# Moving the g product of a row block to VectorE, straight from PSUM

## The diff under test

ScalarE no longer copies the four banks into `row`. VectorE waits for each bank itself and writes the product of bank and g into `row`. It does this after the low halves of the first two pieces of the next row block, where it multiplied in place after the third; ScalarE now makes the high halves of all four pieces one after the other. The last row block was already done this way, and stays as it was.

```diff
--- before.py
+++ after.py
@@ -551,18 +551,9 @@
                 nc.scalar.activation(listed[0:SLOT, b, HI, :], listed_f[0:SLOT, b, :], ACT.Copy, scale=A_SCALE) \
                     .then_inc(listed_hi, 1)
 
-            def evacuate_row(v):
-                if not (isinstance(v, int) and v == 0):
-                    act.wait_ge(row_used, v)
-                for c in range(CH):
-                    act.wait_ge(tile_ready, v * CH + (c + 1))
-                    nc.scalar.copy(row[:, bass.ts(c, CW)], banks[c][:, :]).then_inc(tile_evac, 1)
-
             def unit(v, after_first=True):
-                for b in range(UNIT - 1):
+                for b in range(UNIT):
                     split_listed(v + 1, b)
-                evacuate_row(v)
-                split_listed(v + 1, UNIT - 1)
                 if after_first:
                     deviation0(v - 1)
 
@@ -863,8 +854,11 @@
             def scale_row(v):
 
                 i = row_block_of(v, units)
+                for c in range(CH):
+                    dve.wait_ge(tile_ready, v * CH + (c + 1))
+                    nc.vector.tensor_tensor(row[:, bass.ts(c, CW)], banks[c][:, :], g_bc[:, bass.ts(c, CW)],
+                                            ALU.mult).then_inc(tile_evac, 1)
                 dve.wait_ge(tile_evac, v * CH + 2 * CH)
-                link(nc.vector.tensor_tensor(row[:, :], row[:, :], g_bc[:, :], ALU.mult))
                 own = bass.ds(i * P, P)
                 step.done(nc.vector.scalar_tensor_tensor(row[:, own], ident[:, :], q_col[:, bass.ds(i, 1)],
                                                          row[:, own], ALU.mult, ALU.add))
@@ -907,10 +901,11 @@
                                                ALU.mult, ALU.subtract).then_inc(x1_ready, 1)
 
             def unit(v, after_first=True):
-                for b in range(UNIT - 1):
+                for b in range(UNIT // 2):
                     split_listed(v + 1, b)
                 scale_row(v)
-                split_listed(v + 1, UNIT - 1)
+                for b in range(UNIT // 2, UNIT):
+                    split_listed(v + 1, b)
                 step.settle_apart()
                 select(v)
                 if after_first:
@@ -920,7 +915,7 @@
             dve.wait_ge(g_ready, CH)
             unit(0, after_first=False)
             with dve.Fori(1, more * KB + (KB - 1)) as v:
-                step.enter(v - 1, 11)
+                step.enter(v - 1, 10)
                 unit(v)
                 step.leave(more * KB + (KB - 2))
```

## What the kernel has to compute

```python
S = _laplacian(A)             # A * dinv[:, None] * dinv[None, :]
S = _poly(S, theta)           # I + t0*S + t1*S@S,  t = sigmoid(theta)
S = _laplacian(S)
rank = argsort(argsort(-S))   # along a row
S = where(rank < 4, S, 0)
x = (S @ x) @ W.T + b
```

## Baseline

| | before |
|---|---|
| time, median of 3 | 592.74 us (586.19 to 592.77) |
| profiled execution, its own time | 589.65 us |
| its span | 587.5 us |
| PE, DVE, ACT, POOL busy | 424.5, 389.7, 213.2, 217.3 us |
| mean granted TensorE clock | 0.785 |
| DMA over the span | 115.34 MB, mean 196 GB/s |

### One profiled run, no edit

One profiled execution on the slowest core, in us unless ns is written; L12 is line 12 of the kernel. 1 busy time (PEld: TensorE's weight loads), 2 busy tenths in 40 slices (PEclk: granted clock), 3 DMA queues, 4 the chain that ended last, 5 costly groups with the idle time before them and its releaser, 6 DMA issues.

```text
span 587.5 us, 14329 instructions
## 1 busy us (share of the span) xinstructions
PE 424.5 (72%) x5420; PEld 283.8 (48%) x5420; DVE 389.7 (66%) x802; ACT 213.2 (36%) x380; POOL 217.3 (37%) x224
## 2 busy tenths in 40 slices
PE   2845455552968478899979888978888993497783
PEld 2834444452968233344434444434444442397683
DVE  3767777878779733467765657756666776656765
ACT  5758788886456621211212221112222110110112
POOL 0000000002004214777867778677877735000000
PEclk9665555555555568899979899899999987599697
DMA  8877888984102426887668687578788720000001
GB/s 216 229 195 267 260 273 272 284 261 196 47 3 83 168 76 254 324 318 272 253 252 311 257 330 273 217 288 335 273 318 318 282 77 18 2 3 3 2 4 37
DMA packets 27566, 115.34 MB, mean 196 GB/s; under 512 B 12240, under 2 KB 12368, under 8 KB 14544
## 3 DMA queue, kind: packets, MB, share of 16 engines
q0 software_dynamic: 13312, 61.75, 27.9%
q1 hardware_dynamic: 14208, 52.89, 27.8%
HBM read 108.46 MB, written 17.83 MB: 215 GB/s over the span
## 4 chain that ended last, share of the span: by engine, by line
DVE 22%; issue 19%; POOL 16%; DMA 16%; PE 15%; ACT 7%; SPq 2%; POOLq 1%; DVEq 1%; ACTq 0%
POOL gathered L443 7%; DMA slots<-adj 7%; DMA listed_f<-adjT,picks 6%; POOL slots L429 5%; PE bank L1064 4%; PE bank L1065 3%; PE bank L1066 3%; POOL listed_f L420 3%; DVE row L790 2%; DVE slots L669 2%; DVE slots L665 2%; ACT row L536 2%; DMA gathered<-xw,gather_idx 2%; PE bank L1228 1%; DVE row L669 1%
## 5 line engine op out<-in xcount | busy, mean ns | idle before, releaser
L1077 PE MATMUL bank<-ident,slots 128*128 128x128 f16 x512 | 59.2, 308 | 66.4 <-ACT slots L479 50.4
L1064 PE MATMUL bank<-slots,at 128*128 128x64 f16 (+1 forms) x576 | 79.0, 226 | 36.9 <-ACT row L559 31.5
L1064 PE MATMUL bank<-slots,listed 128*128 128x512 f16 x256 | 97.5, 381 | 0.0
L1065 PE MATMUL bank<-slots,listed 128*128 128x512 f16 x256 | 97.3, 380 | 0.0
L1066 PE MATMUL bank<-slots,listed 128*128 128x512 f16 x256 | 97.1, 379 | 0.0
L1077 PEld LDWEIGHTS bank<-ident,slots 128*128 128x128 f16 x512 | 51.0, 144 | 71.3 <-ACT slots L479 44.2
L443 POOL DMA_INDIRECT gathered<-xw,gather_idx x60 | 76.3, 1271 | 24.2 <-issue 15.2
L429 POOL DMA_INDIRECT slots<-r_pairs,picks x64 | 64.5, 1008 | 40.0 <-issue 21.1
L1065 PE MATMUL bank<-slots,at 128*128 128x64 f16 (+1 forms) x576 | 79.0, 226 | 0.0
L1066 PE MATMUL bank<-slots,at 128*128 128x64 f16 (+1 forms) x576 | 78.6, 225 | 0.0
L1064 PEld LDWEIGHTS bank<-slots,at 128*128 128x128 f16 x576 | 53.9, 102 | 49.5 <-ACT row L559 36.2
(11 more groups left out here) (185 smaller groups left out, 895.6 us busy)
## 6 DMA issues: line engine op xcount, KB each, us to landing
slots<-adj SPq DMA_DIRECT2D x16, 1024.0 KB, 6.7
slots<-r_pairs SPq DMA_DIRECT2D x16, 1024.0 KB, 4.8
r_pairs<-slots SPq DMA_DIRECT2D x8, 1024.0 KB, 8.7
r_pairs<-row SPq DMA_DIRECT2D x8, 1024.0 KB, 8.6
listed_f<-adjT,picks POOLq DMA_INDIRECT x64, 3.2
slots<-r_pairs,picks POOLq DMA_INDIRECT x64, 4.5
gathered<-xw,gather_idx POOLq DMA_INDIRECT x60
g_bc<-xT SPq DMA_DIRECT2D x1, 512.0 KB, 10.9
```

The costliest lines, as they stand in the source:

```text
L1064: nc.tensor.matmul(acc, lhs_hi, rhs_hi, start=start, stop=False, skip_group_check=skip)
L1065: nc.tensor.matmul(acc, lhs_hi, rhs_lo, start=False, stop=False, skip_group_check=skip)
L1077: ins = nc.tensor.transpose(banks[t][:, :].bitcast(F16)[:, bass.ts(k, P)], nat[u][:, part, bass.ts(h * KB // 2 + k, P)], ident16[:, :])
```

## Timing with the edit

The kernel now needs 4.6% less time.

| | before | after |
|---|---|---|
| time, median | 592.75 us (586.19 to 597.42, 4 runs) | 562.85 us (559.73 to 565.04, 4 runs) |
| ratio, 95% interval | | 0.9537, 0.949 to 0.9584: faster |
| profiled execution, its span | 589.65, 587.5 us | 565.04, 563.3 us |
| PE, DVE, ACT, POOL busy | 424.5, 389.7, 213.2, 217.3 us | 415.2, 390.8, 183.8, 199.7 us |
| thirteen turns, first gather to first gather | 245.65 to 470.41 us, 17.29 us each | 242.24 to 444.27 us, 15.54 us each |

The time fell by 29.9 us. Thirteen turns account for 22.7 of the 24.6 us between the two profiled executions. The mean granted clock of the whole execution rose from 0.785 to 0.961, but that is not the gain: between 20 and 200 us it went from about 0.5 (1.2 GHz) to 1.00 (2.4 GHz), and TensorE was as busy as before, 25.08 us between 60 and 110 us in both.

The account below looks back on a forecast made before the run. GpSimd's serial issue of indirect DMAs was taken to set the pace in sixteen turns, with TensorE close behind. The sum was 592.7 - 19.3 (stalled issues) + 1.6 (given back) = 575 us, range 567 to 584.

Parts of the forecast that it names:

- 19.3 us of stalled gather issues: In sixteen turns from about 230 to 490 us: 60 gather issues, 76.3 us together, would fall to 0.95 us each.
- The turn of about 15.4 us: Expected turn length after the change, with TensorE and the DMA engines nearly full; before, two first gathers were 16.39 us apart.
- banks come free no later: Per turn, VectorE's product grows from 2.29 to about 2.5 us within its slack; bank release got no term.
- the give-back: Loss against the gain from nearly full TensorE and DMA engines and remaining low-clock turns: 1 to 2 us, 1.6 in the sum.
- The two turns of 19.7 us: Seen twice before the change, read as turns of low granted clock, which were expected to stay.
- The other side: Denser matmuls lower the clock; if half the turns became long, thirteen take 230 us, total about 598; slower by over 2%: 0.04.
- the forecast gain of 17.7 us: Whole kernel: 19.3 us of stalls removed, 1.6 us given back, from 592.7 to 575 us.

## Review

### Why the prediction was right in direction and too small

**The cause.** The stage treats one row block per turn. Two limits of nearly the same length stood in each turn, and the change removed both. One was GpSimd's serial row of twelve DMA issues: 15.3 us, and about 1.4 us more in which a gather issue stood behind VectorE's multiplication of two SBUF operands. The other was a loop through the banks of PSUM: their copies stood in program order behind the third adjacency piece, so the banks came free only when its DMA had landed, and that DMA was issued only after slots that TensorE still had to free. With the stalls removed and the copies' late place kept, eight of thirteen turns took 16.27 us on average, and five took 18.3 to 19.4 us, four of them with a fall of the granted clock. The four combinations show it (time as a ratio to the kernel before):

| | product in SBUF | product from PSUM |
|---|---|---|
| behind the third piece | 1 (kernel before) | 0.9965 |
| behind the second piece | 0.9852 | 0.9537 (the change) |

(The third piece is the third of four pieces of the adjacency that each row block fetches.) One half alone gave 0.35%, which cannot be told from nothing, the other 1.5%, and both 4.6%. Each half uncovers the other's limit. That the place acts through the landing of that piece was shown too: with the product from PSUM left behind the third piece, but all four pieces issued ahead of the waits for slots, the kernel took 565.62 us, a ratio of 0.9578.

**Right: who is held up, by what, and how much.** The prediction read 19.3 us of stalled gather issues and named the product with both operands in SBUF. After the change 19.0 us of issue time were gone. A two-input instruction of 2.29 us put back into the changed kernel brought 562.85 to 584.51 us; a one-input instruction of the same 2.29 us left it at 562.07 us. The Trainium skill, on the page "SBUF — State Buffer", section "Who interferes with whom", says that a VectorE instruction with two SBUF inputs contends with a GpSimd instruction that reads SBUF, that the order of issue decides who is blocked, and that one with at most one SBUF input, outside the 2-port modes, does not contend. The traces agree for GpSimd: 2.94 us against 0.94 us for the same issue, and in the kernel before the issue from 405.13, under way when the product began at 405.29, took 0.94 us. They do not show VectorE blocked in its turn: that product began 0.03 us after ScalarE's last copy and took its usual 2.29 us.

**Wrong: that removing the stall is by itself worth 19.3 us.** The prediction took all 19.3 us as lying on the path. With the product from PSUM left behind the third piece, the stalls were gone and the kernel took 592.0 us, the same as before (ratio 0.9965): in front of its issues for R rows (slots) GpSimd stood idle for 58.4 us instead of 40.0, and 29.3 us of them, instead of 18.5, were waits for TensorE. The turn of about 15.4 us that the prediction expected was GpSimd's own time; the loop through the banks, 16.26 us and so right under the usual turn of 16.4 to 17.4 us, was never added up.

**Wrong: the earlier release of the banks was put at nothing.** The prediction said only that "banks come free no later". They came free earlier, and this had no term in the sum. TensorE's matmuls waited 28.7 us for the copies between 236 and 480 us, in the same trace that the prediction was made from. The term cannot be priced alone: moved without the change of operand it gave 9.9 us of medians (589.92 to 579.98), and on top of that change 29 us (592.0 to 562.85), or 25 us by the ratios.

**Wrong in sign: the give-back.** The prediction took 1 to 2 us off the gain, for fuller engines and for turns of low clock that stay. The low clock went. Between 240 and 440 us the mean granted clock rose from 0.96 to 1.00. The two turns of 19.7 us became one of 17.2 us and one of ordinary length, 6.8 us of the 22.7 us that thirteen turns gained (39.4 - 17.2 - 15.4). The rest, 15.9 us, is eleven turns that went from 16.85 to 15.4 us. Nor were both long turns turns of low clock, as the prediction took them. In the one from 296.68 us the clock fell to 0.54 and GpSimd waited 3.08 us for TensorE. In the one from 367.41 us the clock fell to 0.57 too, but the turn is long by a gap of 3.35 us in front of one slots issue, behind which the trace shows no wait, and the clock was back at 1.00 before that gap. The same turn of the changed kernel, the one of 17.2 us, has such a gap of 2.17 us at a clock of 1.00. Timeline of the kernel before, and then of the changed kernel:

```profile
378.05 1.01 POOL L429 DMA_INDIRECT slots<-r_pairs,picks  x1 [3.35 <-issue]
```

```profile
358.22 1.01 POOL L429 DMA_INDIRECT slots<-r_pairs,picks  x1 [2.17 <-issue]
```

**The other side.** Denser matmuls at a lower clock, at 598 us, did not come: TensorE's busy time from 240 to 440 us rose from 174.50 to 187.75 us, and the clock rose with it.

**Left open.** What makes GpSimd's gap in that one turn, and whether a fall of the clock lengthens a turn or only comes with a long one, no run here separates. The two profiled executions differ by 24.6 us and the medians by 29.9 us, so of the 12.2 us by which the forecast gain of 17.7 us fell short, the traces show only 6.9. Executions of the kernel before vary from 586 to 597 us, the changed kernel's from 560 to 565 us. That the number of low-clock turns makes this spread would fit, but only one execution of each was traced.

### What to carry to other kernels

When a wait ends on an engine that is busy all the time, add up the next loop before pricing its removal: follow one buffer from its release to its next release, through every engine's program order, and see how far under the present turn it lies. A bank's release must not stand in program order behind a wait for data that the same stage is still fetching; once the product read PSUM, moving it ahead of that wait gave 25 us here and fetching that data earlier 23 us, by the ratios. And where GpSimd issues DMAs at full pace, let VectorE read at most one operand from SBUF in its long instructions.

### What the runs showed of the hardware

Both kinds of GpSimd instruction that were seen to start under a VectorE instruction of 2.29 us with two SBUF inputs were held until that one ended: a copy of 0.20 us took 1.54 to 2.25 us and ended with it, and an indirect DMA's issue of 0.95 us ended 0.81 to 0.85 us after it. From this we estimate that all but the first 0.1 to 0.15 us of an issue's work comes after the point where it is held. An issue that had begun 0.13 us or more before VectorE's instruction took its usual 0.94 to 0.97 us. VectorE's instruction kept its 2.29 us in either case. Under the product from PSUM, and under the eight largest of a row (2.29 us, one SBUF input), no issue was held.

The product of 2048 columns took 2.29 us from SBUF in one instruction and 2.48 us from PSUM in four. Taking over ScalarE's copies cost VectorE 0.19 us a turn.

In each of the two traced kernels whose banks come free only after the third piece has landed, the granted clock fell in four or five of thirteen turns, in one of them to 0.57 right after a stretch in which TensorE was mostly idle (1.14 of 4 us busy). It fell in two turns of the changed kernel with the stall put back (1.90 of 4 us busy, then 0.57), in one of the kernel that fetches all four pieces first, and in none between 240 and 440 us of the changed kernel itself. It did not fall after every such stretch: the kernel before was busy for 0.68 us between 384 and 388 us and stayed at 1.00.
